# Attention one-hots partly on ScalarE, and node stages with VectorE's turn in two halves

### Which function is being tuned?

```python
h = jnp.maximum(_layernorm(x), 0.0)
x = x + segment_sum((h @ W0)[col] * edge_weight[:, None], row) + b0          # L0
# L1: three times, with elu between them:
h = (x @ W).reshape(n, heads, c)
e = leaky_relu(alpha_src[src] + alpha_dst[dst], 0.2)
e = exp(e - segment_max(e, dst)[dst]); alpha = e / (segment_sum(e, dst)[dst] + 1e-16)
out = segment_sum(alpha[:, :, None] * h[src], dst) + b
# L2: gate * filt * neighbours, mean by node, batch norm, relu
# L3: largest message by node, then two dense layers
```

### Which lines change?

Three things. In `attend`, ScalarE makes the 128-column one-hots: one Square for each pair, of the distance between a column's number and the edge's place, then one Relu of 1 minus that for eight pairs. VectorE keeps the 256-column ones. In `update_nodes`, VectorE's turn becomes `take_in` (sums to normalized node) and `hand_out` (`out` and `own`), and the next group's `take_in` comes ahead of `hand_out`. In `unload_sums`, the store from the second buffer no longer waits for the one from the first.

```diff
 # unload_sums, SyncE
                     sp.wait_ge(copied[i], it + 1 + UP)
-                    if i == 1:
-                        sp.wait_ge(stored[0], it * 16 + 16 + UP)
 # update_nodes, VectorE
-            with dve.Fori(0, NG // 2) as turn:
-                for i in range(2):
-                    it = turn * 2 + i
...
+            def take_in(turn, i):
+                it = turn * 2 + i
+                x, s, ex = xs[i], ss[i], exs[i]
+                if has_sums:
+                    dve.wait_ge(gathered[i], turn * per_slot + (g0[i] + per_turn))
...
+            def hand_out(turn, i):
+                it, own = turn * 2 + i, owns[i]
+                for j in range(len(tables)):
+                    sig.wait_before(dve, f"table{j}_stored", it, 16)
+                for r, blocks in enumerate(rounds):
+                    sig.wait(dve, f"product{r}_made", it)
...
+                    sig.raise_(last, "out_made" if r == len(rounds) - 1 else "bank_read")
+                if placed is not None:
+                    sig.wait(dve, "out_made", it)
+                    sig.raise_(nc.vector.tensor_copy(own[:, :, :], out[:, :, F - own_width:F]), "own_copied")
+                    sig.wait(dve, "own_copied", it)
+            take_in(0, 0)
+            with dve.Fori(0, NG // 2 - 1) as turn:
+                take_in(turn, 1)
+                hand_out(turn, 0)
+                take_in(turn + 1, 0)
+                hand_out(turn, 1)
+            take_in(NG // 2 - 1, 1)
+            hand_out(NG // 2 - 1, 0)
+            hand_out(NG // 2 - 1, 1)
 # attend, ScalarE
+            def near_hots(it, j, a):
+                g = it * 8 + (2 * j + a)
+                act.wait_ge(meta_loaded[j], it * 16 + 16 + UP)
+                act.wait_ge(s["summed"], it * (8 * PAIRS) + ((2 * j + a) - 1) * PAIRS + UP)
+                act.wait_ge(s["near_hots"], g + UP)
+                for pair in range(PAIRS):
+                    last = nc.scalar.activation(apart[:, pair, :], k.iota[:, 0:P], ACT.Square, scale=-1.0,
+                                                bias=index[j][:, a, 2 * TPR + 2 * pair:2 * TPR + 2 * pair + 1])
+                last.then_inc(s["apart_made"], 1)
+                act.wait_ge(s["apart_made"], g + 1 + UP)
+                nc.scalar.activation(hot[a][:, :, 0:P], apart[:, :, :], ACT.Relu, scale=-1.0, bias=k.ones[:, 0:1]
+                                     ).then_inc(s["near_hots"], 1)
...
                 last.then_inc(s["columns_filled"], 1)
+                for a in range(2):
+                    near_hots(it, j, a)
                 extra.store(act, n, j % 2)
 # attend, VectorE
-                for t in (2 * pair, 2 * pair + 1):
-                    q = t % 2
-                    last = nc.vector.tensor_scalar(hot[a][:, pair, q * P:P + q * WIN], k.iota[:, 0:P + q * P],
-                                                   index[j][:, a, 2 * TPR + t:2 * TPR + t + 1], None, ALU.is_equal)
+                t = 2 * pair + 1
+                last = nc.vector.tensor_scalar(hot[a][:, pair, P:3 * P], k.iota[:, :],
+                                               index[j][:, a, 2 * TPR + t:2 * TPR + t + 1], None, ALU.is_equal)
 # attend, TensorE and SyncE wait for both kinds
                         pe.wait_ge(s["hots"], it * 8 + (2 * j + a + 1) + UP)
+                        pe.wait_ge(s["near_hots"], it * 8 + (2 * j + a + 1) + UP)
...
                     sp.wait_ge(s["hots"], it * 8 + (2 * j + 2) + UP)
+                    sp.wait_ge(s["near_hots"], it * 8 + (2 * j + 2) + UP)
```

More of the change, by code:

```diff
@@ new lines, in take_in @@
+            def take_in(turn, i):
[3 more added lines that the diff above has]
+                    dve.wait_ge(gathered[i], turn * per_slot + (g0[i] + per_turn))
+                if has_x:
+                    sig.wait(dve, f"x_loaded{i}", turn, 16)
+                if loop:
+                    H = loop
+                    sums_w, sums_m = s[:, :, KL:KL + H], s[:, :, KL + H:KL + 2 * H]
+                    sig.wait(dve, f"extra_loaded{i}", turn, 16)
+                    sig.raise_(nc.vector.tensor_tensor(el[:, :, :], ex[:, :, KL:KL + H], ex[:, :, KL + H:KL + 2 * H], ALU.add), "l0")
+                    sig.raise_(nc.vector.tensor_scalar(m0[:, :, :], sums_w, 0.5, -BIG, ALU.is_lt, ALU.mult), "l1")
+                    sig.wait(dve, "l0", it)
+                    sig.raise_(nc.vector.scalar_tensor_tensor(el[:, :, :], el[:, :, :], 0.2, el[:, :, :], ALU.mult, ALU.max), "l2")
+                    sig.wait(dve, "l1", it)
+                    sig.raise_(nc.vector.tensor_tensor(m0[:, :, :], m0[:, :, :], sums_m, ALU.add), "l3")
+                    sig.wait(dve, "l2", it)
+                    sig.wait(dve, "l3", it)
+                    sig.raise_(nc.vector.tensor_tensor(mx[:, :, :], m0[:, :, :], el[:, :, :], ALU.max), "l4")
+                    sig.wait(dve, "l4", it)
+                    nc.vector.tensor_tensor(ab[:, 0, :, :], m0[:, :, :], mx[:, :, :], ALU.subtract)
+                    sig.raise_(nc.vector.tensor_tensor(ab[:, 1, :, :], el[:, :, :], mx[:, :, :], ALU.subtract), "l5")
+                    sig.wait(dve, "ab_exp", it)
+                    sig.raise_(nc.vector.tensor_tensor(den[:, :, :], sums_w, ab[:, 0, :, :], ALU.mult), "l6")
+                    sig.wait(dve, "l6", it)
+                    sig.raise_(nc.vector.scalar_tensor_tensor(den[:, :, :], den[:, :, :], 1e-16, ab[:, 1, :, :], ALU.add, ALU.add), "l7")
+                    sig.wait(dve, "l7", it)
+                    sig.raise_(nc.vector.reciprocal(den[:, :, :], den[:, :, :]), "l8")
+                    sig.wait(dve, "l8", it)
+                    for j in range(2):
+                        last = nc.vector.tensor_tensor(ab[:, j, :, :], ab[:, j, :, :], den[:, :, :], ALU.mult)
+                    sig.raise_(last, "l9")
+                    sig.wait(dve, "l9", it)
+                    for j, of in enumerate((s, ex)):
+                        by_head = of[:, :, 0:KL].rearrange("p n (h c) -> p n h c", h=H)
+                        last = nc.vector.tensor_tensor(by_head, by_head, ab[:, j, :, :].rearrange(
+                            "p n (h o) -> p n h o", o=1).to_broadcast([P, GROUP, H, KL // H]), ALU.mult)
+                    sig.raise_(last, "l10")
+                    sig.wait(dve, "l10", it)
@@ L1076, in _ @@
                     if mode == "elu":
                         sig.wait_before(dve, "h_turned", it)
[L1078 to L1088, removed]
-                        for j in range(GROUP):
-                            last = nc.vector.bn_stats(stats[:, j, :], x[:, j, :])
-                        sig.raise_(last, "n0")
-                        sig.wait(dve, "n0", it)
-                        dve.sem_inc(k.held, 1)
-                        for j in range(GROUP):
-                            last = nc.vector.bn_aggr(mv[:, j, :], stats[:, j, :])
-                        sig.raise_(last, "stats_made")
-                        sig.wait(dve, "dev_made", it)
-                        sig.raise_(nc.vector.reciprocal(rstd[:, :], dev[:, :]), "n1")
-                        sig.wait(dve, "n1", it)
-                        sig.raise_(nc.vector.scalar_tensor_tensor(shift[:, :], mv[:, :, 0], -1.0, rstd[:, :], ALU.mult, ALU.mult), "scale_made")
@@ L1102, in _ @@
-                    for j in range(len(tables)):
-                        sig.wait_before(dve, f"table{j}_stored", it, 16)
-                    for r, blocks in enumerate(rounds):
-                        sig.wait(dve, f"product{r}_made", it)
-                        for b, a in enumerate(range(blocks[0], blocks[-1] + 1, BANK)):
-                            n = min(BANK, blocks[-1] + 1 - a)
-                            last = nc.vector.tensor_tensor(out[:, a:a + n, :], ps_o[:, b, 0:n * F].rearrange("p (n f) -> p n f", n=n),
-                                                           over_blocks(b_out[:, :], n), ALU.add)
-                        sig.raise_(last, "out_made" if r == len(rounds) - 1 else "bank_read")
@@ L1111, in _ @@
-                    if placed is not None:
-                        sig.wait(dve, "out_made", it)
-                        sig.raise_(nc.vector.tensor_copy(own[:, :, :], out[:, :, F - own_width:F]), "own_copied")
-                        sig.wait(dve, "own_copied", it)
+                    sig.raise_(nc.vector.tensor_tensor(s[:, :, 0:KL], s[:, :, 0:KL], ex[:, :, 0:KL], ALU.add), "sums_finished")
+                    sig.wait(dve, "sums_finished", it)
+                if lift is not None:
+                    sig.wait(dve, "lift_made", it)
+                    for bank, (a, n) in enumerate(((0, 4), (4, GROUP - 4))):
+                        last = nc.vector.tensor_tensor(s[:, a:a + n, :], ps_l[:, bank, 0:n * D].rearrange("p (n f) -> p n f", n=n),
+                                                       over_blocks(b_in[:, :], n), ALU.add)
+                    sig.raise_(last, "u0")
+                    sig.wait(dve, "u0", it)
```

(58 more changed lines are left out.)

### What does the profiler show before the change?

The page is one execution under the profiler, slowest core; times in us unless marked ns, Lnnn a source line. Parts: engine busy times, 40 slices in busy tenths (PEclk is TensorE's granted clock), DMA queues, the critical chain, the costliest instruction groups (busy, mean ns, idle before and its releaser), DMA issues. The chain is left out here.

```text
span 21205.8 us, 230512 instructions
## 1 busy us (share of the span) xinstructions
PE 11090.0 (52%) x47533; PEld 8108.7 (38%) x47533; DVE 11215.5 (53%) x42294; ACT 2673.7 (13%) x6003; POOL 13940.3 (66%) x14343
## 2 busy tenths in 40 slices
PE   6666677665355543555435554355553333344444
PEld 5444454443244432444324443244433333223333
DVE  5888868887344434555445554455544444433333
ACT  0000000000111111111111111111112111111111
POOL 0777717776377766777567775677754777457775
PEclk9999999999777766777667776677765666655555
DMA  1333330000222233222222222222223333344454
GB/s 43 104 106 107 106 26 5 4 4 10 81 79 79 79 85 77 73 74 72 67 70 72 74 74 67 63 67 68 68 70 93 105 105 105 108 132 153 154 154 131
DMA packets 1996737, 1702.85 MB, mean 80 GB/s; under 512 B 788401, under 2 KB 1718575, under 8 KB 1980216
## 3 DMA queue, kind: packets, MB, share of 16 engines
q0 software_dynamic: 454464, 740.12, 13.8%
q1 hardware_dynamic: 1083822, 728.17, 11.7%
q10 hardware_dynamic: 458095, 231.36, 3.9%
HBM read 1223.74 MB, written 481.39 MB: 80 GB/s over the span
## 5 line engine op out<-in xcount | busy, mean ns | idle before, releaser
L1626 POOL DMA_INDIRECT p_rows<-gat_table,p_meta x4992 | 5101.5, 1022 | 1616.3 <-issue 1520.4
L723 POOL DMA_INDIRECT p_rows<-table_l,p_meta x3328 | 3157.3, 949 | 1505.6 <-issue 1059.3
L676 PE MATMUL p_ps_sum<-p_hot,p_rows 128*128 128x256 f32 (+1 forms) x6656 | 1553.9, 400 | 2162.5 <-DVE p_rows L761 1335.7
L1740 DVE TENSOR_TENSOR acc<-p_ps_sum,acc 102x256 f32 (+1 forms) x2496 | 1046.2, 419 | 2710.6 <-PE p_ps_sum L1864 2670.7
L1864 PE MATMUL p_ps_sum<-p_hot,p_rows 128*102 128x256 f32 (+3 forms) x9984 | 2404.8, 394 | 15.9 <-DVE p_hot L1719 15.7
L676 PEld LDWEIGHTS p_ps_sum<-p_hot,p_rows 128*128 128x128 f32 x6656 | 1357.6, 242 | 2390.8 <-issue 2206.4
L459 POOL DMA_INDIRECT ordered_dst<-p_moved,p_place x1664 | 1594.8, 958 | 948.7 <-issue 525.1
L434 PE MATMUL p_ps_read<-p_table,p_low_t 128*128 128x98 f32 x6656 | 1884.3, 444 | 434.4 <-DVE p_picked L380 434.4
L1864 PEld LDWEIGHTS p_ps_sum<-p_hot,p_rows 128*102 128x102 f32 (+1 forms) x9984 | 1841.9, 208 | 488.6 <-issue 49.3
L459 POOL DMA_INDIRECT ordered_src<-p_moved,p_place x1664 | 1594.9, 958 | 553.1 <-issue 506.3
L1962 POOL DMA_INDIRECT p_rows<-table_l,p_meta x1664 | 1570.5, 944 | 567.6 <-issue 545.3
(11 more groups left out here) (318 smaller groups left out, 18008.1 us busy)
## 6 DMA issues: line engine op xcount, KB each, us to landing
p_attr<-ordered_src SPq DMA_DIRECT2D x208, 512.0 KB, 4.5
gated_kept<-p_gated ACTq DMA_DIRECT2D x208, 512.0 KB, 2.8
p_factor<-gated_kept SPq DMA_DIRECT2D x208, 512.0 KB
p_factor<-edge_row SPq DMA_DIRECT2D x104, 1024.0 KB
best_rows<-p_back ACTq DMA_DIRECT2D x104, 1024.0 KB
p_moved<-in_edge_attr SPq DMA_DIRECT2D x207, 512.0 KB
p_rows<-table_l,p_meta POOLq DMA_INDIRECT x4992
p_rows<-gat_table,p_meta POOLq DMA_INDIRECT x4992
```

The lines of the kernel that those rows point to most:

```text
L676: last = self.nc.tensor.matmul(self.ps[pair % n][0:self.width, 0:P + j * P], row_of_tile(2 * pair + j), self.hot[h][:, pair, j * P:P + j * ...
L723: pool.indirect_dma_start(out=rows[h][:, t, :], out_offset=None, in_=table, in_offset=bass.IndirectOffsetOnAxis(ap=index[:, t:t + 1], axis ...
L1626: pool.indirect_dma_start(out=rows[j][:, t, :], out_offset=None, in_=table, in_offset=bass.IndirectOffsetOnAxis(ap=of[:, a, u:u + 1], axis ...
L1740: nc.vector.tensor_tensor(to, ps_sum[pair % SLOTS][0:W, :], to, ALU.add).then_inc(s["added"], 1)
```

### How fast was the old version?

| what | value |
|---|---|
| median of 3 runs | 21,196.65 us (21,195.38 to 21,198.83) |
| profiled execution, and its span | 21,207.49 us, 21,205.8 us |
| GpSimd busy | 13,940.3 us, 66% |
| VectorE busy | 11,215.5 us, 53% |
| TensorE busy | 11,090.0 us, 52% |
| ScalarE busy | 2,673.7 us, 13% |
| gathers of the attention passes (L1626) | 4,992, mean 1022 ns |
| gathers of the two other sum passes (L723) | 3,328, mean 949 ns |
| one-hots of the attention passes on VectorE (L1719) | 4,992, 1,351.9 us busy, mean 319 ns |

### Did it help?

The kernel needs nearly the same time, 0.31% more.

The changed kernel takes 21,262.26 us (median of 8 executions, 21,258.46 to 21,270.32), the kernel before 21,197.65 us beside it (21,190.91 to 21,203.19). The ratio is 1.0031 with a 95% interval of 1.002 to 1.0042: slower by 0.3%. The profiled execution has a span of 21,264.1 us, 58.3 us more than before.

| stages | before, us | after, us | difference |
|---|---|---|---|
| node stages with scatters: residual, elu 1, elu 2 | 351.4, 352.3, 344.5 | 439.7, 480.3, 471.6 | +343.4 |
| node stages without: first, lift, norm | 201.7, 396.5, 413.5 | 151.7, 365.5, 409.2 | -85.3 |
| three attention passes | 2268.7, 2267.6, 2246.2 | 2201.4, 2201.2, 2204.8 | -175.1 |
| five unloads | 272.1 together | 256.8 together | -15.3 |
| all the rest | | | -9.5 |

The account below looks back on a forecast made before the run. The prediction took GpSimd's indirect DMAs (gathers in the attention passes, gathers plus scatters in three node stages) to set the pace where the change acts. Its terms, 425 - 130 - 200 = +95 us, gave about 21,295 us; range 21,170 to 21,410.

Parts of the forecast that it names:

- scatters that wait behind the next group's take-in: Node stages that fill `placed`: VectorE takes in the next group before `out` and `own`, so each scatter starts some 13 us later.
- +425 us forecast: Node stages with scatters: +320 us in the two elu stages and +105 us in the residual stage.
- a scatter that starts 13 us later and gets back 1 us: The two elu stages: later scatter, about 1 us less disturbance; twelve us net in 2 x 13 turns, +320 us.
- 8 us a turn in the residual stage: Residual stage: the take-in is about 5 us long, so +8 us x 13, or +105 us.
- Node stages without scatters: First, lift, norm: the split hides most of VectorE's product wait; 3 to 4 us x 39 turns, -130 us.
- the exposed load: Node stages without scatters: the next group's loads are issued after `out` and are now exposed, 4 to 6 us.
- Unloads: The unload of sums: it waits on each buffer's own store; about 0.
- Attention passes: Gathers there take 390 us too much over 4,992; half was expected back, -200 us.
- a shorter pair of one-hots: Attention passes: without the 128-column one-hot the pair is about 0.2 of 0.54 us shorter, giving half of 390 us back.

### Why was the prediction right on the side and wrong in three of its terms?

The forecast was 21,295 us in a range of 21,170 to 21,410; 21,262 us was measured. The direction and its cause were right; three terms of the sum were mis-sized, and one was nearly right in size for a reason that was only part of the cause. That the sum came within 33 us is in part luck: 82 us too much loss at the scatters stood against 70 us too much gain, 45 in the other node stages and 25 in the attention passes.

**The main cause: scatters that wait behind the next group's take-in.** In the three node stages that fill `placed`, GpSimd's queue runs gather of the next group, scatter of this one. With VectorE's turn split, `own` is copied only after the next group has been taken in, and that group's data arrives only with the gather just ahead of the scatter. So GpSimd idles at the first scatter of 13 of the 14 groups in each stage, 39 waits with 447.2 us, and the three stages grow by 343.4 us, more than the loss of the kernel (58.3 us by the spans). With the old order put back in these three stages alone the kernel took 20,913.5 us, 1.4% less than the one before (21,207.3 us beside it); with the split kept and each scatter issued one gather later it took 20,863.1 us, 1.6% less, and 8.3 us of those waits were left.

**Its size: +425 us forecast, +343 us measured.** The forecast worked out one turn of an elu stage, a scatter that starts 13 us later and gets back 1 us, and took it for 13 turns in each of the two, with 8 us a turn in the residual stage. (Twelve us in 2 x 13 turns are 312, not the 320 of the sum.) The step that failed took one turn, in which the old scatter waited for nothing, for all 39. Nine of the old scatters, three in each stage, had waited too, 51.8 us, so the added wait is 447.2 - 51.8 = 395.4 us; the remaining 395.4 - 343.4 = 52 us came back as shorter turns, 1.3 us in each of 39, where 1 us had been taken. In the turn that the forecast was worked out from, the scatter begins 12.51 us later (21.33 against 8.82 us after the first gather; 13 were forecast), because the gathered data was in use 1.65 us after the last gather ended (13216.02 to 13217.67) and not after 3.3, while the scatter began 2.19 us after the take-in's end (13226.65 to 13228.84) and not after 1.3. The rest of the turn is 1.69 us shorter.

**Node stages without scatters: -130 us forecast, -85 us measured.** The forecast set VectorE's wait for the product, 7.9 us each, against loads that come into the open for 4 to 6 us. Its 769.4 us of waits are those of all six node stages; 461.9 us in 56 waits lie in these three, and 78.7 us of them were left. The first stage gained 50.0 us, the lift stage 31.0 and the norm stage only 4.3. The step that failed is the exposed load. In the first stage it is as forecast, 67.7 us in 13 waits. In the lift stage VectorE waits 82.3 us in 12, up to 7.4 us each. In the norm stage it waits 131.5 us in 12, 11.0 us each, and 59.9 us of the wait for the product are left besides. The load is issued behind the stores of the finished group. The timeline of the norm stage after the change:

```profile
18617.53 0.40 SPq L928 DMA_DIRECT2D table_l<-p_out  x1
18618.11 0.43 SPq L928 DMA_DIRECT2D own<-p_out  x1
...
18619.88 1.46 SPq L914 DMA_DIRECT2D p_ex<-table_l  x1
...
18628.51 0.17 DVE L1058 TENSOR_SCALAR p_count<-cnt_src 128x7 f32 x1 [11.01 <-DMA p_ex<-table_l]
```

The load of `p_ex` is issued at 18619.88, after two stores, and is used 8.6 us later: in this stage the late load took nearly all that the hidden product gave.

**Unloads: 0 forecast, -15.3 us measured,** about 3 us in each of five, in which the store from the second buffer no longer waits for the one from the first. This is a difference of the two traces; it was not tried alone.

**Attention passes: -200 us forecast, -175 us measured.** The size was nearly right: gathers undisturbed at 0.94 us, longer where a one-hot runs beside them. The reason given, that a shorter pair of one-hots holds a gather for less time, is only part of it. Most of the time lost lies in gathers that end 0.82 us after a 256-column one-hot, whenever they started: 258 of 343 us beyond 0.944 us each in the kernel before, 153 of 177 after the change (there for example 9254.35 to 9255.17 us). The Trainium skill, "SBUF — State Buffer", section "Who interferes with whom", says that a VectorE instruction in a mode with two ports takes a port pair that GpSimd needs for its whole length, and that the later one of the two is fully blocked until it ends; it counts tensor_scalar, which makes these one-hots, among the operations that can enter such a mode. The trace agrees: these gathers end a constant 0.82 us after the one-hot's end, as if they resumed there. One that started 0.19 us ahead of its one-hot was held too (9213.66 and 9213.85 us, with one copy from PSUM added). But a held gather also sets the start of the next. Where VectorE's turns are even, in the stretch of a chunk in which it also scales rows, the two engines fall into step, and a gather then costs VectorE's whole turn in place of GpSimd's 1.25 us. The excess below is the sum, over the gathers, of what each takes beyond 0.944 us (a gather with no one-hot beside it); about 45 us more lie in 14 or 15 gathers of some 4 us each near the starts of the passes, in every kernel.

| kernel | VectorE's turn where rows are scaled, us | gather there when in step, us | mean of all 4,992, ns | excess there, us | excess elsewhere, us |
|---|---|---|---|---|---|
| before | 1.65 | 1.35 | 1,022 | 124 | 219 |
| after the change | 1.46 | 1.15 | 988 | 61 | 116 |
| after, all one-hots on VectorE | 1.65 | 1.35 | 1,021 | 127 | 212 |
| after, the 128-column one-hots on VectorE as a comparison of two tensors | 1.66 | 1.35 | 1,034 | 238 | 164 |
| after, with one PSUM copy added | 1.66 | 1.35 | 1,022 | 174 | 171 |
| after, with two PSUM copies added | 1.85 | mostly 0.94 | 984 | 18 | 137 |

Where rows are scaled the loss in step is the turn less 1.25 us: 0.40 and 0.21 us for the first two lines of the table, and so gathers of 0.94 + 0.40 = 1.34 and 0.94 + 0.21 = 1.15 us, as the traces have it. There the 128-column one-hot on ScalarE helped by the 0.2 us that it took from the turn. One added copy from PSUM, which is no one-hot, took the whole gain of the passes back; a second one, with VectorE 446 us busier, gave it back, because at 1.85 us the engines no longer stay in step. The turn sets what a gather in step loses, not how many are in step: at the same turn of 1.65 us the excess there goes from 124 to 238 us.

That accounts for 63 of the 167 us by which the gathers became shorter. The other 103 us lie where VectorE's turns vary with the products that it waits for. Of these, 59 us lay in 573 gathers that ended 0.38, 0.70 or 0.82 us after a 128-column one-hot; with these one-hots gone from VectorE they are gone, and with them put back there 56 us of such gathers are back. Some 41 us more lie in the gathers held by a 256-column one-hot, 0.27 us longer each before and 0.19 us after. How much of these 41 us is the shorter pair, as forecast, and how much the moment at which the next gather meets it, was not separated.

It is not only the form with a scalar operand that holds a gather. With the 128-column one-hot as a comparison of two tensors, 1,028 gathers end 0.82 us after that comparison, and they carry 329 us of the excess. The mean gather was 1,034 ns, 13 ns more than with a scalar operand, because where rows are scaled nearly all gathers were in step (238 us of excess against 127); elsewhere the loss was smaller (164 against 212). Why this form catches more of them there stays open. With both one-hots off VectorE nothing was tried.

### What carries over to other kernels?

Before a producer's turn is split so that the next group comes in ahead of this group's results, read the queue of the engine that consumes them: if gather and scatter share one in-order queue, the split needs the gather to run one group further ahead, or the scatter waits for the whole take-in. Loads that are issued behind the end of a group come into the open when the work that hid them is moved; follow each to its use and price it from its issue. Where gathers run beside a loop of VectorE, compare the loop's turn with the gather's own step and not only the engine's busy time.

### What did the runs show of the hardware that was not expected?

More work on VectorE made the kernel faster: from one added copy a turn to two, the ratio to the kernel before went from 1.0106 to 1.0029 (21,467.0 and 21,272.9 us), while VectorE's busy time rose from 11,235.6 to 11,681.9 us. Where rows are scaled, most of GpSimd's gathers had been in step with VectorE's loop at 1.65 us a turn, and at 1.85 us most ran at their own 1.25 us again.

The length of the instruction that holds a gather did not set the loss there: in the kernel before and in the one with a single copy added a pair of 0.54 us and a one-hot of 0.34 us each gave gathers of 1.35 us, at the same turn of 1.65 us. A comparison of two tensors, 0.28 us long, held gathers to 1.35 us as well: they ended 0.82 us after it, as after a one-hot with a scalar operand.
